# The next image's first two score groups ahead of the normalised rows' turning and the gates, in a hybrid of two attention layers and routed experts

**Trace summary.** How to read it: one execution, slowest core, us unless ns; L and a number is a source line. 1 busy time by engine, 2 the same in 40 slices (tenths; PEclk the granted TensorE clock), 3 DMA queues, 4 the chain that set the end, 5 groups by cost and what they waited for, 6 DMA issues and landing times. The chain is left out here.

```text
span 1731.6 us, 25454 instructions
## 1 busy us (share of the span) xinstructions
PE 1430.5 (83%) x8772; PEld 807.5 (47%) x8772; DVE 1193.7 (69%) x1970; ACT 930.7 (54%) x1234; POOL 60.0 (3%) x61
## 2 busy tenths in 40 slices
PE   4898999899989898989999998989899988411145
PEld 3336643565346533753366336643565355211124
DVE  4697669856995598657976697669756973577612
ACT  3673658466855585557646774668366844100002
POOL 1000000000000000000000000000000000000330
PEclk9899999999999999999999999999999998655557
DMA  5402450047004600371035302450047003300339
GB/s 139 117 1 62 104 155 2 26 109 186 1 25 103 170 24 25 74 165 58 2 97 119 104 1 70 103 148 1 29 106 185 1 1 74 114 0 0 132 55 359
DMA packets 62255, 140.54 MB, mean 81 GB/s; under 512 B 12816, under 2 KB 33040, under 8 KB 62096
## 3 DMA queue, kind: packets, MB, share of 16 engines
q1 hardware_dynamic: 52624, 106.88, 24.6%
q0 software_dynamic: 9472, 31.72, 5.7%
HBM read 35.80 MB, written 27.00 MB: 36 GB/s over the span
## 5 line engine op out<-in xcount | busy, mean ns | idle before, releaser
L799 ACT ACTIVATE probs<-ps 128x1024 f32<-128x1024 f32 x512 | 490.5, 1035 | 100.3 <-PE ps L478 88.6
L1138 DVE TENSOR_TENSOR dacc<-dacc,probs 128x1024 f32<-128x1024 f32 x320 | 368.7, 1218 | 0.6 <-ACT probs L799 0.6
L478 PE MATMUL ps<-q_st,k_st 97*128 97x512 f32 x1024 | 325.1, 440 | 21.5 <-DMA q_st<-probs 16.3
L478 PEld LDWEIGHTS ps<-q_st,k_st 97*128 97x128 f32 x1024 | 178.4, 195 | 256.3 <-ACT probs L799 182.0
L510 PE MATMUL ps<-probs,v_sb 128*32 128x512 f32 x2048 | 276.7, 612 | 0.0
L1107 DVE RECIPROCAL rec<-ps 128x512 f32<-128x512 f32 x32 | 107.4, 3358 | 54.3 <-PE ps L492 54.3
L1457 ACT ACTIVATE t_out<-rps 128x512 f32<-128x512 f32 x16 | 8.9, 595 | 219.5 <-PE rps L1445 194.5
L1135 DVE TENSOR_TENSOR dacc<-probs 128x1024 f32<-128x1024 f32 x64 | 73.8, 1195 | 40.7 <-ACT probs L799 28.9
L850 ACT ACTIVATE probs<-ps 128x1024 f32<-128x1024 f32 x64 | 65.6, 1025 | 59.1 <-PE ps L615 59.1
L510 PEld LDWEIGHTS ps<-probs,v_sb 128*32 128x32 f32 x2048 | 44.4, 109 | 102.9 <-issue 78.0
L378 PE MATMUL ps<-xn_hi,w_hi 128*128 128x512 f32 x256 | 82.6, 404 | 8.8 <-DVE xn_lo L1050 8.3
(11 more groups left out here) (212 smaller groups left out, 2092.3 us busy)
## 6 DMA issues: line engine op xcount, KB each, us to landing
q_st<-hi SPq DMA_DIRECT2D x256, 128.0 KB, 2.4
k_st<-hi SPq DMA_DIRECT2D x128, 128.0 KB, 2.3
q_st<-lo SPq DMA_DIRECT2D x128, 128.0 KB, 2.4
probs<-in_x POOLq DMA_DIRECT2D x8, 1024.0 KB, 5.4
k_st<-lo SPq DMA_DIRECT2D x64, 128.0 KB, 2.3
t_sb<-in_x POOLq DMA_DIRECT2D x8, 1024.0 KB, 5.2
t_rows<-t_tok SPq DMA_DIRECT2D x8, 1024.0 KB, 6.0
ln_rows<-t_sb SPq DMA_DIRECT2D x8, 1024.0 KB, 7.1
```

The costliest lines, as they stand in the source:

```text
L478: mm = pe.matmul(ps[:, 2 * (n % BANKS) + i, :], k_st[0:STACK + 1, h, kt * P:kt * P + P], q_st[0:STACK + 1, h, half * HALF:half * HALF + HA ...
L799: act.activation(probs[:, n % RING, :], two_banks(2 * (n % BANKS)), ACT.Exp, scale=QK_SCALE).then_inc(exp_done, 1)
L1138: ins = dve.tensor_tensor(acc, acc, probs[:, n % RING, :], ALU.add)
```

**Timings so far.**

| what | value |
|---|---|
| time, median of 3 (lowest to highest) | 1733.91 us (1728.39 to 1735.35) |
| the profiled execution's own time, and its span | 1733.32 us, 1731.6 us |
| TensorE (PE) busy | 1430.5 us, 83% |
| VectorE (DVE) busy | 1193.7 us, 69% |
| ScalarE (ACT) busy | 930.7 us, 54% |
| exponentials, L799, 512 of 128x1024 | 490.5 us, 1035 ns each |
| sums, L1138, 320 of 128x1024 | 368.7 us, 1218 ns each |
| store of the normalised rows, ln_rows<-t_sb, 1024 KB, 8 times | 7.1 us from issue to landing (median) |
| TensorE idle ahead of the matmul of the bound, in the second turn | 1.68 us |

**Task.**

```python
# x: (8, 256, 32, 32) f32: 8 images, 256 channels, 1024 tokens; 8 heads of 32 channels
def conv_attn(x):                                     # layer 0, per image
    xn = group_norm(x) * w + b                        # 32 groups
    q, k, v = split(qkv_w @ xn + qkv_b)
    weight = softmax((q * s).T @ (k * s))             # 1024 x 1024 per head
    return x + proj_w @ (weight @ v) + proj_b
x = conv_attn(x)
t = tokens(x)                                         # (8, 1024, 256)
t = t + performer(ln(t))                              # layer 1: exp features, context, output projection
t = t + routed_experts(ln(t))                         # gates = ln(t) @ gate_w; sinkhorn over all 8192 tokens;
return channels(t)                                    # top 1024 tokens of each of 8 experts, times its 256 x 256
```

**Patch.** The bound's sum (`bound_scores`) is taken inside the output projection, and the decision (`decide`) right before the second normalisation. `begin` issues the next image's first two score groups, and their two exponentials, ahead of the turning of the normalised rows and of the gates; the third group stands between the turning and the gates. The gates' own turning moves behind the first value matmuls. Row 96 is zeroed by a DMA of its own from a tensor of zeros, after the scores of the image before; the maxima are written to it only where they are needed. The normalised rows of both layer norms lie in `dacc` (before, those of the second lay in `t_sb`), so the first sum of the next image waits for their store (`ln_stored`), and the load into `t_sb` no longer waits for stores. `yn` has a place of its own. VectorE normalises six tiles of rows and ScalarE two (before, four each). GpSimd's loop over the images is written out.

```diff
+V_BANKS = 0, 1, 4, 6
+NORM_DVE = 6
...
+        with nc.sbuf_tensor("yn", [P, KC, T], F32) as yn:
+            pass
...
-        ln_tok = t_sb[:].rearrange("p k n -> p (k n)").rearrange("p (t c) -> p t c", t=TT)
-        ln1_tok = dacc[:].rearrange("p j n -> p (j n)").rearrange("p (t c) -> p t c", t=TT)
-        yn = probs[:, Q_SLOT:Q_SLOT + KC, :]
+        ln_tok = dacc[:].rearrange("p j n -> p (j n)").rearrange("p (t c) -> p t c", t=TT)
...
# GpSimd
                 pool.wait_ge(v_mm[0], it * 4 + 4)
                 pool.sem_inc(x_turn, 1)
-                pool.wait_ge(stored, it * STORES + STORES)
                 pool.dma_start(t_sb[:], x_rows[bass.ds(it, 1)].rearrange("o p k n -> p (o k) n")).then_inc(x_again, 16)
...
             def row_of_maxima(it):
-                pool.wait_ge(neg_mx_ready, it + 1)
-                pool.sem_inc(x_turn, 1)
-                pool.dma_start(q_st[STACK:STACK + 1, :, :].rearrange("o h (q n) -> o (h q) n", n=P).bitcast(F32),
-                               neg_mx.bitcast(F32)).then_inc(max_row, 16)
-
-            with pool.Fori(0, B - 1) as it:
+                pool.wait_ge(no_max_ready, it + 1)
+                pool.sem_inc(no_max_seen, 1)
+                skip = pool.value_load(no_max[0:1, 0:1], min_val=0, max_val=1)
+                with pool.If(skip == 0):
+                    pool.wait_ge(zero_row, it * 16 + 16)
+                    pool.wait_ge(neg_mx_ready, it + 1)
+                    pool.dma_start(row, neg_mx.bitcast(F32)).then_inc(max_row, 16)
+                with pool.Else():
+                    pool.sem_inc(max_row, 16)
...
+            for it in range(B - 1):
                 row_of_maxima(it)
                 for_residual(it)

                 pool.wait_ge(h_done, it * UNITS + UNITS)
+                pool.dma_start(row, zeros).then_inc(zero_row, 16)
                 pool.dma_start(x_sb, x_rows[bass.ds(it + 1, 1)].rearrange("o p k n -> p (o k) n")).then_inc(x_in, 16)
...
# SyncE
-                sp.dma_start(ln2_rows[bass.ds(it, 1)].rearrange("o p t c -> p (o t) c"), ln_tok).then_inc(stored, 16)
+                sp.dma_start(ln2_rows[bass.ds(it, 1)].rearrange("o p t c -> p (o t) c"), ln_tok).then_inc(ln_stored, 16)
...
# TensorE
             def front_end(ia):
                 project_v(0, 1, 1)
-                project_v(0, 3, 2)
-                lengths(ia, 2)
-                lengths(ia, 3)
-                pe.wait_ge(v_done[0], ia * 4 + 1)
-                project_v(0, 0, 3)
                 pe.wait_ge(bound_ready, ia + 1)
                 pe.matmul(ps[:, 2, P:P + 1], ones, in_bound[:, 0:1], start=True, stop=True).then_inc(bound_mm, 1)
+                for pair in (2, 3):
+                    if ia:
+                        pe.wait_ge(t3_done, ia * 4 + pair - 4 - 1)
+                    project_v(0, V_BANKS[pair], pair)
...
+            def begin(it):
+                pe.wait_ge(zero_row, it * 16 + 16)
                 pe.wait_ge(no_max_ready, it + 1)
                 pe.sem_inc(no_max_seen, 1)
                 skip = pe.value_load(no_max[0:1, 0:1], min_val=0, max_val=1)
                 with pe.If(skip == 0):
                     pe.wait_ge(v_done[0], it * 4 + 4)
                     row_maxima(it)
+                    pe.wait_ge(max_row, it * 16 + 16)
                 with pe.Else():
                     pe.sem_inc(max_mm, H * TT)
                     pe.sem_inc(max_t_mm, 1)
-                pe.wait_ge(max_row, it * 16 + 16)
-
-                pe.wait_ge(v_done[0], it * 4 + 4)
+
+                pe.wait_ge(v_done[0], it * 4 + 2)
                 score(it, 0)
                 score(it, 1)
-                if it:
-                    gates_to_tokens(it - 1)
-
-                pe.wait_ge(gate_done, it + 1)
-                score(it, 2)
+
+            def norm_to_gates(it, ahead):
+                if ahead:
+                    pe.wait_ge(v_done[0], it * 4 + 8)
+                pe.wait_ge(t3_done, it * 4 + 4)
+                pe.wait_ge(ln_done[1], it + 1)
+                pe.wait_ge(ln_act, it + 1)
+                for kc in range(KC):
+                    for tt in range(TT):
+                        mm = pe.transpose(ps[:, 4 + 2 * kc + tt // 4, (tt % 4) * P:(tt % 4) * P + P],
+                                          ln_tok[:, tt, kc * P:kc * P + P], ident)
+                    mm.then_inc(ln_t_mm[1], 1)
+                if ahead:
+                    pe.wait_ge(yn_ready, it * 2 + 1)
+                    score(it + 1, 2)
+                pe.wait_ge(yn_ready, it * 2 + 2)
+                for kc in range(KC):
+                    for j in range(G):
+                        mm = pe.matmul(ps[D * j:D * j + D, 7, 0:T // G], gw_sb[:, kc, :],
+                                       yn[:, kc, T // G * j:T // G * j + T // G], start=kc == 0, stop=kc == KC - 1,
+                                       tile_position=(0, D * j))
+                mm.then_inc(gate_mm, 1)
+
+            def back(it, ahead):
+                if it == 0:
+                    pe.wait_ge(v_done[0], it * 4 + 4)
+                    score(it, 2)
                 for n in range(0, NS, 2):
                     for m in (n + 3, n + 4):
                         if m < NS:
                             score(it, m)
                     values(it, n)
+                    if n == 0 and it:
+                        gates_to_tokens(it - 1)
...
# the end of back: lengths(it + 1, 2) and lengths(it + 1, 3) stand inside the output projection
                 if ahead:
                     front_end(it + 1)
-
-                pe.wait_ge(t3_done, it * 4 + 4)
-                pe.wait_ge(ln_done[1], it + 1)
-                pe.wait_ge(ln_act, it + 1)
...
+                    begin(it + 1)
+                norm_to_gates(it, ahead)
...
# ScalarE, the end of back
+                if ahead:
+                    take_v(it + 1, 0, V_BANKS[2], 2)
                 act.wait_ge(norm_shift, it + 1)
-                if ahead:
-
-                    act.wait_ge(v_mm[0], it * 4 + 8)
-                for tt in range(TT // 2, TT):
+                for tt in range(NORM_DVE, TT):
...
                 if ahead:
-                    front_last_v(it + 1)
+                    take_v(it + 1, 0, V_BANKS[3], 3)
+                    begin(it + 1)
                 for kc in range(KC):
                     act.wait_ge(ln_t_mm[1], it * 2 + kc + 1)
                     act.activation(yn[:, kc, :], two_banks(4 + 2 * kc), ACT.Copy).then_inc(yn_ready, 1)
...
# VectorE
                         if kt == 1:
+                            if n == 2:
+                                dve.wait_ge(ln_stored, it * 16 + 16)
                             ins = dve.tensor_tensor(acc, probs[:, (n - 2) % RING, :], probs[:, n % RING, :], ALU.add)
...
                     for tt in (2 * b, 2 * b + 1):
                         ins = dve.bn_stats(st[:, tt, :], t_tok[:, tt, :])
+                    if ahead and b == 2:
+                        bound_scores(it + 1)
...
                 if ahead:
-
-                    dve.wait_ge(v_mm[0], it * 4 + 8)
-                normalise_tokens(ln_tok, range(TT // 2)).then_inc(ln_done[1], 1)
+                    decide(it + 1)
+                normalise_tokens(ln_tok, range(NORM_DVE)).then_inc(ln_done[1], 1)
                 if ahead:
-                    bound_scores(it + 1)
                     assert norm.n == GN_STEPS, norm.n
                     maxima(it + 1)
```

More of the change, by code:

```diff
@@ L62 @@
 TILE_DMAS = 3 * G * 16
-STORES = 3 * 16
+STORES = 2 * 16
 TILES = ((("k", 0), ("q", 0), ("k", 1), ("q", 1)),
@@ L104, in program, with images @@
     table = nc.dram_tensor("route_table", (P, 2 * SL), F32, kind="Internal").ap()
-    images(nc, x, consts, gn_w, gn_b, w0, b0_qk, b0_v, wp, bp, w1, wo, bo, proj4, gate_w, t3, ln2, gates)
+    zeros = nc.dram_tensor("zeros", (H * TT, P), F32, kind="Internal").ap()
+    images(nc, x, consts, gn_w, gn_b, w0, b0_qk, b0_v, wp, bp, w1, wo, bo, proj4, gate_w, t3, ln2, gates, zeros)
     routing(nc, consts, experts, t3, ln2, gates, table, out)
-def images(nc, x, consts, gn_w, gn_b, w0, b0_qk, b0_v, wp, bp, w1, wo, bo, proj4, gate_w, t3, ln2, gates):
+def images(nc, x, consts, gn_w, gn_b, w0, b0_qk, b0_v, wp, bp, w1, wo, bo, proj4, gate_w, t3, ln2, gates, zeros):
     with ExitStack() as ctx:
@@ L227, in images @@
         max_row = sem("max_row")
+        zeros_ready = sem("zeros_ready")
+        zeros_out = sem("zeros_out")
+        zero_row = sem("zero_row")
         score_mm = sem("score_mm")
@@ L266, in images @@
         stored = sem("stored")
+        ln_stored = sem("ln_stored")
         x_rows = x.rearrange("b (k p) n -> b p k n", p=P)
@@ L297, in for_residual @@
                 pool.sem_inc(x_turn, 1)
-                pool.wait_ge(stored, it * STORES + STORES)
                 pool.dma_start(t_sb[:], x_rows[bass.ds(it, 1)].rearrange("o p k n -> p (o k) n")).then_inc(x_again, 16)
+            row = q_st[STACK:STACK + 1, :, :].rearrange("o h (q n) -> o (h q) n", n=P).bitcast(F32)
             def row_of_maxima(it):
```

(66 more changed lines are left out.)

**Outcome.** The kernel now needs 1.6% more time.

The changed kernel takes 1760.3 us (median of 4, 1754.28 to 1768.37) against 1734.63 us before (median of 4, 1728.39 to 1735.73): a ratio of 1.0158, 95% interval 1.0107 to 1.021. It is slower by some 26 us, above the predicted range.

A forecast was written before the change was run, and what follows sets the result against it. The prediction took VectorE's first sum, which frees the ring slot for the seventh exponential, to bound each turn: 1734 us plus 5 us for six loop turns and 1 us for the last gives 1740 us, range 1726 to 1750.

The forecast's parts named there:

- 5 us lost over the six loop turns: First sum and seventh exponential up to 1.8 us later per loop turn, 11 us together; taken as 5 us.
- 1 us in the last: Last turn, without a back edge: the first sum's wait for the store loses about 1 us.
- the way to a slower time: Loop turns: back edge keeps all its 6 us, giving 1734 + 11 + 1 = 1746 us; chance of slower 0.40.
- the size of that wait: First sum waits for the store issued at 414.60, landing 7.1 us later, 421.7: at best 0.9 us won per loop turn.
- The lead of TensorE: At the turn between images: first value matmuls at about 416.6 instead of 419.02, some 2.4 us earlier.
- the steady stretch: The part after the turn between images, which TensorE's lead of some 2.4 us was said not to reach.
- frees the ring: VectorE's first sum frees the slot the seventh exponential needs; ScalarE stood 1.31 us for it before the change.
- The loop's back edge: VectorE, gates' copy to first sum: some 4 of 6.04 us idle come with it; the last turn has 1.97 us.
- the copy of the gates: VectorE's last copy of the gates, moved behind the first value matmuls: about 418.2 instead of 416.35, 1.8 us later.
- the hoped gain: At the turn, TensorE's waits of 1.68 us for the bound and 1.12 us for the maxima go; faster given 0.15.

**Why the prediction was wrong.**

**The main cause.** The change puts the rows of the second norm into the buffer of the sums, so the first sum of each next image waits until the store of those rows has landed. That wait makes the kernel slower: the changed kernel took 1760.3 us against 1734.6 before, and with the rows back in `t_sb`, so that no sum waits for a store, and the new order kept, it took 1732.85 us (ratio 0.9985, interval 0.996 to 1.001). The wait and the earlier load of the image alone, in the old order, made the kernel before 1.9% slower (1770.8 us). In the trace the first sums wait 58.1 us for the store in seven turns, and each begins within 0.1 us of the store's landing; through the ring of six exponentials TensorE then stands 2 to 8 us for ScalarE. Of the 30 us between the profiled executions of the changed kernel and the one with the rows back, 17 lie in the last turn and image, which no back edge of VectorE's loop closes, and 12 in the six loop turns.

**What was forecast.** 1740 us: 5 us lost over the six loop turns and 1 us in the last, with 1746 us as the way to a slower time, by the back edge of VectorE's loop. The measured time lies above the whole range of 1726 to 1750.

**The step that failed** is the size of that wait. The prediction saw it, took the store to land 7.1 us after its issue, as it had in the kernel before, and reckoned that at best 0.9 us is won in a loop turn and about 1 us lost in the last. The store landed after 9.7 us (median), with the image's load, freed from its own wait, now running beside the two stores. It was also issued later, 13.6 us after the end of the output projection on the mean of the loop turns, before 12.6. Counted from the end of the output projection the first sum came at 23.2 us on the mean of the six loop turns, before at 20.6, and in the last turn at 23.7, before at 16.8. That is 6 x 2.6 + 6.9 = 22 us of later first sums, against a forecast of 6. But the landing is not all of it: with the load put behind the store again the store landed in 7.7 us, and the kernel still took 1755.9 us (ratio 1.0126, 1.0091 to 1.016). So with about the landing that was assumed, too, the last turn loses more than 1 us: its first sum stood 7.9 us for the store and came 22.0 us after the end of the output projection, where the kernel before had 16.8. The trace before already told of more than 1 us there. Its store of the last turn was issued at 1322.96 us:

```profile
1322.96 0.56 SPq L358 DMA_DIRECT2D ln_rows<-t_sb  x1
```

With 7.1 us that is 1330.1, 2.8 us after that turn's first sum at 1327.24.

**What was left out** is all that comes behind the first sum. The later first sums make 22 us, the two profiled executions lie 35 us apart. From the first sum to the end of the next output projection a loop turn took 162.4 us on the mean, before 161.0; 0.5 us of that are matmuls of the lengths that moved into the output projection. These 1.4 us aren't the wait's: with the rows back in `t_sb` the stretch took 162.9 us, and in the old order with VectorE's loop written out 163.1.

The clock behind the stall was left out too. In the second turn TensorE idled 5.37 us and was granted 0.50 of its clock from 430 to 435 us, 1.2 of 2.4 GHz: four score matmuls took 2.36 us instead of 1.19. The Trainium skill, page "TensorE: Matmul & The Clock Gate", section "HAM oscillation — how this bites in real kernels", tells of a matmul kernel whose waits for DMA let the clock fall, so that each next tile starts cold; the trace agrees, with 2.36 for 1.19 us. But the kernel before fell at its turns too (0.66 from 410 to 415 us, 0.72 from 415 to 420). Over the 45 us behind the output projection the granted clock was 0.92 before and 0.91 after on the mean of the loop turns, in the last turn 0.96 and 0.89. And with the rows back in `t_sb` the same four matmuls took 2.36 us as well, in a kernel as fast as the one before. So the clock isn't shown to be a large part of the loss.

**What was right.** The lead of TensorE is there and larger than forecast: in the second turn the first value matmuls come 4.5 us earlier against the end of the output projection, forecast 2.4. It doesn't reach the steady stretch, because the first sum frees the ring, as forecast. The loop's back edge has a cost of its own, of up to about 6 us: without the wait the first sum came 4.4 to 6.2 us after the copy of the gates in the five loop turns in which it had nothing to wait for, and with the loop written out it began at 406.12 in the second turn, behind a copy that started at 405.98. In the changed kernel the edge lies under the wait for the store, so it wasn't what made it slower.

**A step of that with the wrong sign**: the copy of the gates was to come 1.8 us later, as it moved behind the first value matmuls. In the second turn it came 14.0 us after the end of the output projection, before 14.3: the larger lead of TensorE made up for it. So the forecast's way to a slower time didn't come: with the rows back in `t_sb` and the back edge kept, the first sum of a loop turn came 20.7 us after the end of the output projection on the mean, before 20.6.

**Where the hoped gain went.** With the rows in `t_sb` the new order was worth nothing measurable as long as VectorE's loop was a loop (ratio 0.9985), since the back edge held the first sum in the loop turns. With the loop written out as well the kernel took 1700.5 us (ratio 0.9809), and the old order with its loop written out 1721.8 us (0.993): the new order is worth 21 us where nothing behind it holds the first sum.

**What stays open.** Of the 35 us between the two profiled executions, 24 lie in the six loop turns and 11 in the last turn and image; in the end of that image TensorE was granted half its clock from 1490 to 1510 us, in the kernel before 0.67 and 0.70 of it in the matching stretch. The old order with the wait and the early load showed the same, 0.50 from 1500 to 1520 us. Why the clock stayed low longer in these two wasn't tried. The kernel with the load behind the store and the one with the rows in `t_sb` differ by 14 us in the profiled executions, which their first sums explain (6 x 0.9 + 7.9), but by 23 us in the medians.

**What to carry to other kernels.**

When a change moves data into another buffer to save a wait, ask who writes that buffer next and what that writer then waits for; a store to memory that was off every path becomes a wait of its landing time. Don't take the landing time from the old trace if the change also lets another transfer start beside it, and look for the turn in which nothing else covers the wait. A lead of one engine is worth what the engine that frees its ring allows: look at that engine's first instruction after the turn before reckoning with the gain.

**What the runs showed of the hardware.**

- The back edge of VectorE's loop over the images costs 4.4 to 6.2 us of idle in the five turns with no other wait (6.15 us in the second), and none when the loop is written out (there the next sum began at 406.12 after a copy of 0.23 us from 405.98). The Trainium skill, page "Advanced Engine Details and Errata", section "Control Flow Timing", gives a branch about 51 ns and a compare-and-branch about 108 ns; here the 6.15 us are more than fifty times that, so the branch by itself isn't the cost. The same page of the Trainium skill, section "ISA Cache", gives an engine 32 KB of cached instructions in lines of 256. That a long loop body must be loaded anew at its back edge would fit. One of the queues that the profile lists as carrying instructions, q14, moved 82 packets (0.67 MB) with VectorE's loop and 60 (0.49 MB) with it written out, in the old order as in the new. So the loop does fetch more; that the idle waits for these packets is not shown.
- Three transfers of 1 MB at the same time took 7.5 to 9.7 us each to land (medians), where the same three took 5.2 to 7.1 us when the load started after the stores.
- A stall of TensorE of about 5 us was followed by a stretch at half the clock: four score matmuls took 2.36 us, at the full clock 1.19. In the kernel before, the granted clock of that turn fell to 0.66 from 410 to 415 us and was 0.72 from 415 to 420; TensorE had idled 1.68 us up to 408.53 and 1.12 us up to 414.88.
